# Which queue loads the edge features, and when finished totals are turned, in two edge stages of a graph network

## The diff under test

In the last edge stage the load of the edge features moves from SP to the end of ScalarE's step, with the same wait for `product`, and SP stores group g-4 in step g in place of g-5. In the third edge stage TensorE finishes group g-2 ahead of `add_up(g)` in place of g-1 at the end of the step; ScalarE takes out group g-3 in place of g-2 and SP stores g-4 in place of g-3.

```diff
@@ block.sync @@
-                def load_features(g):
-                    if not g.real:
-                        return
-                    wait(sp, product, g.n - 1)
-                    sp.sem_inc(passed_sp, 1)
-                    sp.dma_start(ef[:, g.b, :, :].rearrange("c k p -> c (k p)"),
-                                 features_at[:, bass.ds(g.n * SPAN, SPAN)]).then_inc(ef_in[g.b], 16)
...
                     if layer == 2:
                         load_raw(g)
                         store_features(g.back(2))
-                        store(g.back(3))
-                    else:
-                        load_features(g)
-                        store(g.back(5))
-                walk_groups(sp, step, 5 if layer == 3 else 3, unroll=4)
+                    store(g.back(4))
+                walk_groups(sp, step, 4, unroll=4)
@@ block.scalar @@
+                def load_features(g):
+                    if not g.real:
+                        return
+                    wait(act, product, g.n - 1)
+                    act.sem_inc(passed_act, 1)
+                    act.dma_start(ef[:, g.b, :, :].rearrange("c k p -> c (k p)"),
+                                  features_at[:, bass.ds(g.n * SPAN, SPAN)]).then_inc(ef_in[g.b], 16)
...
                         empty(g.back(3))
                         relu_message(g.back(2))
+                        load_features(g)
                     walk_groups(act, step, 3, unroll=4)
                 else:
                     def step(g):
                         copy_indices(g.back(-2))
                         features(g)
                         empty(g.back(1))
-                        take_out(g.back(2))
-                    walk_groups(act, step, 2, unroll=4)
+                        take_out(g.back(3))
+                    walk_groups(act, step, 3, unroll=4)
@@ block.tensor @@
                     def step(g):
                         features(g)
+                        finish(g.back(2))
                         add_up(g)
                         features2(g.back(1))
-                        finish(g.back(1))
-                    walk_groups(pe, step, 1, unroll=4)
+                    walk_groups(pe, step, 2, unroll=4)
```

## What the kernel has to compute

```python
# third layer
feat = weight * cj
msgs = feat[src]
h = jax.ops.segment_sum(msgs, dst, num_segments=weight.shape[0])
return h * ci
...
# fourth layer
ef = jax.nn.relu(edge_attr @ We1 + be1) @ We2 + be2
tw = jax.nn.sigmoid(ts @ Wt + bt)
ef = ef * tw
combined = jnp.concatenate([x[row], ef], axis=1)
msg = jax.nn.relu(combined @ Wn1 + bn1) @ Wn2 + bn2
out = jax.ops.segment_sum(msg, col, num_segments=x.shape[0])
```

## Where the time went without the edit

| what | value |
|---|---|
| time, median of 3 (lowest, highest) | 4059.9 us (4047.77, 4065.5) |
| profiled execution: own time, span | 4046.25 us, 4044.4 us |
| mean granted TensorE clock, share of full | 0.937 |
| PE, DVE, ACT, POOL busy, share of the span | 85%, 74%, 51%, 48% |
| third edge stage: first to last start of L1417 | 2275.8 to 2786.5 us |
| last edge stage: first to last start of L1415 | 3152.6 to 3743.3 us |
| PE busy, 2450 to 2550 us (third edge stage) | 90.69 us, clock 1.00 |
| PE busy, 3450 to 3550 us (last edge stage) | 83.82 us, clock 0.93 |

### Its profile

How to read it: one execution, slowest core, us unless ns; L and a number is a source line. 1 busy time by engine, 2 the same in 40 slices (tenths; PEclk the granted TensorE clock), 3 DMA queues, 4 the chain that set the end, 5 groups by cost and what they waited for, 6 DMA issues and landing times. The chain is left out here.

```text
span 4044.4 us, 110663 instructions
## 1 busy us (share of the span) xinstructions
PE 3448.9 (85%) x19154; PEld 2478.3 (61%) x19155; DVE 3010.4 (74%) x12217; ACT 2061.0 (51%) x6178; POOL 1928.4 (48%) x2461
## 2 busy tenths in 40 slices
PE   1399998999899999999888789997665888888898
PEld 1288887988655555555555445454554777777554
DVE  5899997888799999999877444445998344333798
ACT  0033333777677777777566444443555122221566
POOL 0177775222344444444334577774332666564333
PEclk9999999999999999999999899997555999999999
DMA  5144454777312222222499555555776344343887
GB/s 190 29 112 110 112 110 119 219 212 213 121 57 57 57 57 57 57 57 57 126 293 293 172 173 175 174 173 188 240 238 210 121 136 127 124 128 116 247 275 247
DMA packets 506617, 604.83 MB, mean 150 GB/s; under 512 B 84996, under 2 KB 342156, under 8 KB 506208
## 3 DMA queue, kind: packets, MB, share of 16 engines
q1 hardware_dynamic: 356006, 268.00, 21.7%
q0 software_dynamic: 94080, 233.17, 21.7%
q10 hardware_dynamic: 56448, 102.79, 6.9%
HBM read 370.66 MB, written 248.60 MB: 153 GB/s over the span
## 5 line engine op out<-in xcount | busy, mean ns | idle before, releaser
L1219 POOL DMA_INDIRECT group_gathered<-rows,group_idx x784 | 741.9, 946 | 404.3 <-issue 206.7
L998 PE MATMUL edge_p_z<-w,edge_xT 128*128 128x512 f32 x1568 | 747.5, 599 | 0.0
L1096 DVE SCALAR_TENSOR_TENSOR edge_pick<-edge_p_z,is_rel,edge_pick 128x128 f32<-128x128 f32 x2352 | 641.9, 342 | 23.6 <-issue 13.3
L813 POOL DMA_INDIRECT edge_gathered<-rows,edge_idx x392 | 375.1, 957 | 488.9 <-PE edge_p_T L976 470.7
L1689 PEld LDWEIGHTS node_p_y<-node_sumrows,node_place 128*128 128x128 f32 x2352 | 371.0, 238 | 371.0 <-issue 193.2
L1689 PE MATMUL node_p_y<-node_sumrows,node_place 128*128 128x128 f32 x2352 | 434.2, 340 | 191.5 <-DVE node_place L1727 120.2
L1021 PEld LDWEIGHTS edge_p_sum<-edge_msg,edge_one_hot 128*128 128x128 f32 x3136 | 439.8, 191 | 194.0 <-issue 105.3
L813 POOL DMA_INDIRECT edge_gathered<-in_x_aug,edge_idx x392 | 370.7, 946 | 298.0 <-ACT edge_idx L797 200.2
L1021 PE MATMUL edge_p_sum<-edge_msg,edge_one_hot 128*128 128x132 f32 (+1 forms) x3136 | 480.5, 276 | 2.4 <-DVE edge_acc L1123 2.4
L998 PEld LDWEIGHTS edge_p_z<-w,edge_xT 128*128 128x128 f32 x1568 | 258.8, 190 | 206.1 <-DVE edge_pick L1096 168.5
L1621 ACT ACTIVATE node_out<-node_y,node_shift,node_rstd 128x128 f32<-128x128 f32 x784 | 322.7, 482 | 60.0 <-DVE node_shift L1798 58.2
(11 more groups left out here) (237 smaller groups left out, 7510.2 us busy)
## 6 DMA issues: line engine op xcount, KB each, us to landing
rows<-node_out ACTq DMA_DIRECT2D x294, 256.0 KB, 3.1
node_x<-rows POOLq DMA_DIRECT2D x294, 256.0 KB, 4.0
tight<-group_out SPq DMA_DIRECT2D x196, 256.0 KB, 2.8
node_sumrows<-tight SPq DMA_DIRECT2D x588, 64.0 KB, 3.4
sums<-edge_out SPq DMA_DIRECT2D x392, 66.0 KB
node_x<-in_x_aug POOLq DMA_DIRECT2D x98, 264.0 KB, 3.1
sums<-edge_out SPq DMA_DIRECT2D x392, 64.0 KB
features_at<-group_ef SPq DMA_DIRECT2D x98, 256.0 KB
```

Of the source, the lines that this page charges most:

```text
L813: pool.indirect_dma_start(gathered[:, t.slot, :], None, rows_in, bass.IndirectOffsetOnAxis(ap=idx[:, t.slot:t.slot + 1], axis=0))\
L998: ins = pe.matmul(p_z[t.b][:, rels, :], x, c.w1[:, rels, :], start=True, stop=True)
L1096: dve.scalar_tensor_tensor(pick[:, r % 2, j, :], p_z[j][:, r, :], c.is_rel[:, bass.ds(t.n, 1), r], pick[:, r % 2, j, :], ALU.mult, ALU.add ...
L1219: pool.indirect_dma_start(gathered[:, g.b, k, :], None, rows_in, bass.IndirectOffsetOnAxis(ap=idx[:, g.slot, k:k + 1], axis=0))\
```

## Forecast, written ahead of the run

The prediction took the last edge stage to be bound by a loop over two groups through SP's wait, then by GpSimd's gathers. Its sum: 4059.9 - 86 (last stage) + 8 (third stage) = 3982 us, range 3945 to 4016.

## Timing with the edit

Change in run time: -1.5%.

The changed kernel takes 4001.0 us (median of four, 3984.5 to 4010.3) against 4062.7 us of the kernel before, now also a median of four: ratio 0.985, 95% interval 0.981 to 0.988.

| first to last finish of the 98 groups, us (a step) | before | after |
|---|---|---|
| third edge stage | 510.7 (5.26) | 559.5 (5.77) |
| last edge stage | 590.5 (6.09) | 484.6 (5.00) |

The account below looks back on a forecast made before the run.

Parts of the forecast that it names:

- a loop over two groups: Last edge stage: SP's wait for the product of g-2 holds back ready stores, making a step 6.09 us on average.
- The next limit: Last edge stage after the change: GpSimd's four gathers with issue, 5.1 us with loop turns, 5.2 us a group with jitter.
- +0.1 us a group, +8 us in all: Third edge stage: the finish moved ahead of the sums delays the weighing, in a loop spanning two groups.
- The delay: Third edge stage: of about 0.5 us put before the second feature matmul, some 0.2 us delays the weighing.
- The gain: Last edge stage: 97 steps each 0.89 us shorter, 86 us saved.
- My strongest way to the other side: Another wait keeps the last stage's pace; third stage's loop grows 0.2 us a group: about 4080 us; chance of slower 0.02.
- The saved wait ahead of the finish: Third edge stage: the wait saved in front of TensorE's finish is mostly hidden under the feature matmul.

## Looking back

### Why the prediction was right and where it was wrong

**The main cause.** The forecast was 3982 us; the kernel took 4001 us. It is faster because in the last edge stage SP's queue no longer holds finished outputs behind a wait for TensorE's product. With that part alone it took 3953.6 us against 4060.6 us, ratio 0.974. The third stage's part gives over half of it back: alone it took 4117.9 us, ratio 1.014.

**The last stage, right in mechanism.** I said that the pace is a loop over two groups: product, SP's wait for it, store, landing, copy, turned rows, one-hot rows, join, finish. Putting the store ahead of the load on SP, for a group one newer, with no second queue, also gave ratio 0.974 and 5.02 us a step, so the loop came from the place of the store in SP's order. In both kernels the granted clock of the stage rose with it, from 0.94 to 1.00; what share of the gain that is was not tried. In the kernel before SP's queue stood 4.5 us a group before the load, with a ready store behind it (waits of SP's queue from 3250 to 3650 us: total, times, longest):

```profile
SPq L1247 <- PE group_p_z L1379: 286.1, 64, 7.1
```

The Trainium skill says in "DMA: Bandwidth & Descriptors", "Anatomy of one DMA — SWDGE (gpsimd) path", that the transfer engines never wait for semaphores; the issuing sequencer does, ahead of dispatch. The trace agrees: the wait is on SP's queue, ahead of the load.

**The next limit, right in kind, sized a little too high.** I took 5.1 us for four gathers and their loop turns and added 0.1 for jitter. The measured step is 5.00 us, what four times 0.945 us of work and 0.3 us between two make; no run shows the two additions. So the stage saved 106 us and not 86. TensorE at 96% busy looked like an equal candidate; with one matmul of each step left out it worked 17.8 us less in 300 us and the step stayed at 5.00 us (one run).

**The step that failed: the third stage's "+0.1 us a group, +8 us in all".** (By its own 0.1 us it would be 10 us over 97 steps.) The loop was the right one. SP loads raw features behind the feature store, which waits for the weighing; the weighing waits for the second feature matmul; and the finish now stands ahead of that. With the feature store moved one group back, which gives the raw load a group of slack, the stage fell from 5.77 to 4.98 us a step and its waits for raw features from 54.3 us in 300 us to none. But the growth was mis-sized: 0.51 us a step, 49 us in the profile, 57 us with that part alone. The loop over two steps has two parts, worked out here from start times: the way from the first feature matmul to the end of the weighing, and the way from there, over the feature store and the raw load, to the feature matmuls two steps after the first ones. Of steps that began between 2300 and 2775 us (89 before, 81 after) the first part took 5.20 us on average before and 5.85 after, the second 5.44 and 5.87; half of their growth is 0.54 us a step. It has two causes:

- The delay, which I put at 0.2 us. In steps at full clock the first part grew from 5.18 to 5.52 us, 0.34 us, or 0.17 us a step. A stretch without slow steps bears this out: from 2423.5 to 2500.3 us a step took 5.48 us, against 5.25 us over the same stretch before.
- The granted clock, which I put at nothing. It fell in 16 of the 81 steps, against 1 of 89 before. Such a step took 6.1 us, while one at full clock without a further wait took 4.4 us. Its first part took 7.2 us in place of 5.52. It also held up the step behind it, which belongs to the other of the two interleaved rounds of the loop: the second part that ran over a slow step took 7.4 us in place of 5.5. Together that is about 0.35 us a step, an estimate by averages over all steps. So the larger share of the loss, some 34 of 49 us, goes with the fallen clock; no run changed the clock alone.

What TensorE did before the clock fell: each of the 16 slow steps began behind a wait for raw features of 1.98 to 2.64 us; 7 other waits of 1.98 us or more were not followed by one. Such waits are long because they alternate, for example 4.4, 6.3, 4.8, 6.2 and 4.4 us a step from 2430 us on: one step meets its raw features in time and the next takes the whole wait. Alternating by itself costs little: with the finish at the end of the step the steps alternated between 4.4 and 6.3 us for a stretch too, no wait was above 2.1 us, the clock fell in 3 of 88 steps, and the stage took 5.31 us a step.

**The total, right in part by luck.** The gain was put 20 us too low and the loss 41 us too low. The two errors have opposite signs, so the sum is only 19 us off. My strongest way to the other side let the third stage grow by 0.2 us a group at most; it grew by 0.51, and the last stage's gain outweighed it.

**What in the third stage's part costs.** With the finish moved back to the end of the step, still for the group two back, the third stage takes 5.31 us a step at a clock of 0.99 and the kernel 3953.2 us. So the place of the finish carries the loss, and not the lag, ScalarE's later take-out or SP's later store.

**The saved wait ahead of the finish, right.** I said that saving it is mostly hidden and gains nothing. With the finish at the end of the step for the group two back, whose totals are long ready, the stage runs no faster (5.31 us a step) than with the group one back (5.29 us); the wait for raw features grew instead, from 26.5 to 45.6 us in 300 us.

### What to carry to other kernels

On a queue that both loads and stores, put a transfer whose data are ready ahead of one that must wait for a late event, before reaching for a second queue; that alone was worth 2.6% here. Before moving work forward on the busiest engine, follow what it delays round every loop that returns to that engine, a load's wait on another queue among them: 0.6 us of work a step in a new place cost 57 us. Give such a loop a group of slack first: with the finish in the same new place, one changed number took the stage from 5.77 to 4.98 us a step, the pace of the gathers.

### What the runs showed of the hardware

- Gathers of 128 rows issued by GpSimd came every 1.25 us, 0.95 us of work and 0.30 us between two, and neither stage of any run went below that rate (4.98 to 5.02 us for four at best; the third stage reached it only with the feature store a group later), with TensorE 93 to 96% busy.
- In a stage that kept TensorE 91% busy before, waits of 2.0 to 2.6 us came before each fall of the granted clock, 16 times in 475 us; behind 7 waits as long it did not fall. Behind the wait of 2.35 us the four instructions of the two feature matmuls took 3.26 us, against 1.88 us at full clock.
